# The quantised feed-forward of layer 1: two passes of 8 tiles become one pipeline of 16

### Which function is being tuned?

```python
def _weight_quant(w):
    scale = 1.0 / jnp.clip(jnp.mean(jnp.abs(w)), 1e-05)
    wq = jnp.clip(jnp.round(w * scale), -1.0, 1.0) / scale
    return w + jax.lax.stop_gradient(wq - w)

def _act_quant(x):
    scale = 127.0 / jnp.clip(jnp.max(jnp.abs(x), axis=-1, keepdims=True), 1e-05)
    xq = jnp.clip(jnp.round(x * scale), -128.0, 127.0) / scale
    return x + jax.lax.stop_gradient(xq - x)

def _bitlinear(x, w):
    return jnp.einsum('bsi,oi->bso', _act_quant(x), _weight_quant(w))
gate = jax.nn.silu(_bitlinear(x, w_gate))
up = _bitlinear(x, w_up)
return _bitlinear(gate * up, w_down)
...
x = x + _L1_ffn_ref(_layernorm(x, axis=-1), L1_ffn_w_gate, L1_ffn_w_up, L1_ffn_w_down)
```

### What was edited?

The weight block and the loop are replaced by one block over all 16 tiles. The weights' absolute sums are taken on ACT, one weight matrix at a time, and so is the first of the rounding passes over them. The four input groups are normalised and quantised inside the steps of the pipeline, the first group beside the preparation of the weights; ACT does the scaling and rounding pass of an input group and DVE the cast. The rounding of the hidden tile is one pass instead of two, on DVE for even tiles and on ACT for odd ones. On PE a step now turns the hidden tile before the gate and up products and makes the down products after them. ACT copies the turned hidden tile between its two silu passes.

```diff
-    T = 8
+    T = TILES
...
+    STATS, APPLY, PEAK, QUANT, TURN, KEEP = -6, -5, -4, -3, -2, -1
...
-                    link = chain(dve, link_sem)
...
-                    for i in range(3):
-                        ins = nc.vector.tensor_reduce(sums[:, i:i + 1], raws[i][:], AX_X, ALU.add,
-                                                      apply_absolute_value=True)
-                    ins.then_inc(sums_ready, 1)
-                    dve.wait_ge(sum_done, 1)
-                    link(nc.vector.tensor_scalar(mean[:], ps_sum[:], 1.0 / (INNER * DIM), QUANT_MIN, ALU.mult, ALU.max))
-                    link(nc.vector.reciprocal(inv_mean[:], mean[:]))
-                    for i, w in enumerate((wg, wu, wd)):
-                        r = raws[i]
-                        link(nc.vector.tensor_scalar(r[:], r[:], inv_mean[:, i:i + 1], 1.0, ALU.mult, ALU.min))
-                        nc.vector.tensor_scalar(r[:], r[:], -1.0, ROUND, ALU.max, ALU.add).then_inc(rounded, 1)
...
+                def gate_up(t):
+                    g, i = divmod(t, GROUP)
+                    if i == 0:
+                        pe.wait_ge(sem["xqT_ready"], g + 1)
+                    if t == 0:
+                        pe.wait_ge(sem["w_cast"], 2)
+                        pe.wait_ge(sem["mean_ready"], 3)
+                    for n in range(HALF):
+                        u = t * HALF + n
+                        if u >= 2:
+                            pe.wait_ge(sem["h_ready"], u - 1)
+                        for w, ps in ((wg, psG), (wu, psU)):
...
+                        ins.then_inc(sem["up_done"], 1)
+
+                def down(t):
+                    pe.wait_ge(sem["hq_ready"], t + 1)
...
+                    ins.then_inc(sem["h_turned"], 1)
+
+                def down_products(t):
+                    pe.wait_ge(sem["hqT_ready"], t + 1)
...
+                    for k in range(KI):
+                        ins = nc.tensor.matmul(psD[t % 2][:, 0:DIM], hqT[:, t % 2, k, :], wd[:, k * DIM:(k + 1) * DIM],
+                                               start=(k == 0), stop=(k == KI - 1))
+                    ins.then_inc(sem["down_done"], 1)
...
+                pe.wait_ge(sem["consts"], 1)
+                for i in range(3):
+                    pe.wait_ge(sem["summed"], i + 1)
+                    nc.tensor.matmul(ps_sum[i][:, 0:1], ones[:], sums[:, i:i + 1], start=True, stop=True).then_inc(sem["sum_done"], 1)
+                for step in range(STATS, T + LAG + 1):
+                    if 0 <= step - LAG < T:
+                        down(step - LAG)
+                    if 0 <= step < T:
+                        gate_up(step)
+                    if 0 <= step - LAG < T:
+                        down_products(step - LAG)
+                    if (g := due(step, TURN)) is not None:
+                        turn_group(g)
...
+                def absolute_sum(i):
+                    nc.scalar.activation(absolute[:], raws[i], ACT.Abs, accum_out=sums[:, i:i + 1]).then_inc(sem["summed"], 1)
+                    act.wait_ge(sem["summed"], i + 1)
+
+                def round_weight(i):
+                    act.wait_ge(sem["mean_ready"], i + 1)
+                    nc.scalar.activation(raws[i], raws[i], ACT.Identity, bias=round_up[:],
+                                         scale=inv_mean[:, i:i + 1]).then_inc(sem["w_rounded"], 1)
+
+                def cast_weight(i):
+                    act.wait_ge(sem["w_limited"], i + 1)
+                    nc.scalar.activation((wg, wu, wd)[i][:], raws[i], ACT.Copy, bias=-ROUND).then_inc(sem["w_cast"], 1)
+
+                act.wait_ge(sem["consts"], 1)
+                absolute_sum(0)
+                absolute_sum(1)
+                round_weight(0)
+                round_weight(1)
+                absolute_sum(2)
+                for step in range(STATS, T + LAG + 1):
+                    d = step - LAG
+                    if 0 <= step < T:
+                        for n in range(HALF):
+                            u = step * HALF + n
+                            act.wait_ge(sem["up_done"], u + 1)
+                            if u >= 2:
+                                act.wait_ge(sem["h_ready"], u - 1)
+                            nc.scalar.activation(sg[:, u % 2, :], psG[u % 2][:], ACT.Silu,
+                                                 scale=gs[:, step:step + 1]).then_inc(sem["silu_done"], 1)
+                            if n == 0 and 0 <= d < T:
+                                act.wait_ge(sem["h_turned"], d + 1)
+                                if d >= 2:
+                                    act.wait_ge(sem["down_done"], d - 1)
+                                nc.scalar.copy(hqT[:, d % 2, :, :],
+                                               psT[1][:].rearrange("p (k t) -> p k t", k=KI)).then_inc(sem["hqT_ready"], 1)
+                    elif 0 <= d < T:
+                        act.wait_ge(sem["h_turned"], d + 1)
+                        act.wait_ge(sem["down_done"], d - 1)
+                        nc.scalar.copy(hqT[:, d % 2, :, :],
+                                       psT[1][:].rearrange("p (k t) -> p k t", k=KI)).then_inc(sem["hqT_ready"], 1)
+                    if (g := due(step, QUANT)) is not None:
+                        act.wait_ge(sem["speed_ready"], g + 1)
...
+                            act.wait_ge(sem["xq_ready"], g)
+                        for i in range(GROUP):
+                            t = g * GROUP + i
+                            ins = nc.scalar.activation(v[:, i, :], xn[:, i, :], ACT.Identity, bias=round_up[:],
+                                                       scale=speed[:, t:t + 1])
+                        ins.then_inc(sem["v_ready"], 1)
+                        if g == 0:
+                            cast_weight(0)
+                            cast_weight(1)
+                            round_weight(2)
+                            cast_weight(2)
+                    if (g := due(step, KEEP)) is not None:
+                        act.wait_ge(sem["x_turned"], g + 1)
+                        nc.scalar.copy(xqT[:, g % 2], psT[0][:].rearrange("p (k t) -> p k t", k=KD)).then_inc(sem["xqT_ready"], 1)
+                    if 0 <= step - 1 < T:
+                        t = step - 1
+                        if by_scalar(t):
+                            act.wait_ge(sem["hspeed_ready"], t + 1)
+                            nc.scalar.activation(h[:, t % 2, :], h[:, t % 2, :], ACT.Identity, bias=round_up[:],
+                                                 scale=hspeed[:, t:t + 1]).then_inc(rounded_by[1], 1)
+                        act.wait_ge(rounded_by[by_scalar(t)], rounded_before(t, by_scalar(t)))
...
-                    turn_group(0)
-                    for t in range(T + LAG):
-                        if t < T:
-                            if t % GROUP == 0:
-                                pe.wait_ge(sem["xqT_ready"], t // GROUP + 1)
-                            gate_up(t)
-                            if t % GROUP == 0 and t + GROUP < T:
-                                turn_group(t // GROUP + 1)
-                        if t >= LAG:
-                            down(t - LAG)
-
...
-                    for t in range(T + LAG):
-                        if t < T:
-                            if t >= 2:
-                                dve.wait_ge(sem["hq_ready"], t - 1)
-                            product(t)
-                            quantise(t)
-                        if t >= LAG:
-                            add(t - LAG)
-            s.again()
+                            act.wait_ge(sem["h_turned"], t - 1)
+                        nc.scalar.activation(hq[:, t % 2, :], h[:, t % 2, :], ACT.Copy, bias=-ROUND).then_inc(sem["hq_ready"], 1)
...
+                def limit_weight(i):
+                    dve.wait_ge(sem["w_rounded"], i + 1)
+                    nc.vector.tensor_scalar(raws[i], raws[i], ROUND - 1.0, ROUND + 1.0, ALU.max,
+                                            ALU.min).then_inc(sem["w_limited"], 1)
...
+                def quantise_input(g):
+                    dve.wait_ge(sem["v_ready"], g + 1)
+                    if g:
+                        dve.wait_ge(sem["x_turned"], g)
+                    nc.vector.tensor_scalar(xq[:], v[:], -ROUND, None, ALU.add).then_inc(sem["xq_ready"], 1)
...
+                def quantise(t):
+                    hh, at = h[:, t % 2, :], slice(t, t + 1)
+                    dve.wait_ge(sem["h_ready"], (t + 1) * HALF)
+                    link(nc.vector.tensor_reduce(hpeak[:, at], hh, AX_X, ALU.max, apply_absolute_value=True))
+                    link(nc.vector.tensor_scalar(hpeak[:, at], hpeak[:, at], QUANT_MIN, None, ALU.max))
+                    link(nc.vector.reciprocal(hspeed[:, at], hpeak[:, at]))
+                    nc.vector.tensor_scalar(hspeed[:, at], hspeed[:, at], 127.0, None, ALU.mult).then_inc(sem["hspeed_ready"], 1)
+                    if not by_scalar(t):
```

(145 more changed lines are left out.)

92 lines of the change are left out of this document (added).

### Where does the old version spend its time?

One profiled execution on the slowest core, in us unless ns is written; L12 is line 12 of the kernel. 1 busy time (PEld: TensorE's weight loads), 2 busy tenths in 40 slices (PEclk: granted clock), 3 DMA queues, 4 the chain that ended last, 5 costly groups with the idle time before them and its releaser, 6 DMA issues. The chain is left out here.

```text
span 2501.7 us, 38221 instructions
## 1 busy us (share of the span) xinstructions
PE 1832.7 (73%) x13038; PEld 1445.6 (58%) x13038; DVE 1512.7 (60%) x4130; ACT 1092.0 (44%) x2288; POOL 646.1 (26%) x513
## 2 busy tenths in 40 slices
PE   3988657883745458746888597687868878489997
PEld 2555457882432224425555476455647756389997
DVE  2655455663568756755767554577755422578886
ACT  0433315660124436734655433465643233156664
POOL 1000014763530010004333011333301111045553
PEclk8988858996886668968999799799989989589999
DMA  2000018873100010010000000100010010367773
GB/s 92 14 7 4 19 47 221 193 164 99 42 21 0 0 42 15 6 39 36 1 1 1 36 0 1 38 1 1 1 36 1 0 57 34 126 209 222 230 225 79
DMA packets 51708, 147.83 MB, mean 59 GB/s; under 512 B 10824, under 2 KB 25680, under 8 KB 47440
## 3 DMA queue, kind: packets, MB, share of 16 engines
q1 hardware_dynamic: 33872, 121.50, 14.3%
q0 software_dynamic: 17664, 24.13, 5.7%
HBM read 124.63 MB, written 20.97 MB: 58 GB/s over the span
## 5 line engine op out<-in xcount | busy, mean ns | idle before, releaser
L1795 DVE TENSOR_TENSOR f_weights_low<-f_weights_raw,f_weights_high 128x1024 fp32r<-128x1024 f32 (+2 forms) x115 | 171.4, 1491 | 71.4 <-ACT f_weights_high L1714 70.7
L1672 PE MATMUL f_bank<-f_x_high,f_weights_high 128*128 128x256 f32 x690 | 205.7, 298 | 10.3 <-DVE f_weights_low L1795 5.5
L1672 PE MATMUL f_bank<-f_x_low,f_weights_high 128*128 128x256 f32 x690 | 201.3, 292 | 0.0
L1672 PE MATMUL f_bank<-f_x_high,f_weights_low 128*128 128x256 f32 x690 | 200.8, 291 | 0.0
L1563 POOL DMA_INDIRECT f_rows_got<-rows,f_source x92 | 136.5, 1484 | 131.5 <-DVE f_target L1879 89.6
L351 ACT ACTIVATE x_probsT<-x_scores_turned 128x768 f32<-128x768 f32 (+1 forms) x128 | 98.8, 772 | 160.6 <-PE x_scores_turned L304 80.4
L506 ACT ACTIVATE a_probs<-a_masked,a_negmax 128x128 f32<-128x128 f32 (+1 forms) x256 | 113.3, 444 | 123.5 <-DVE a_negmax L494 120.6
L1714 ACT CAST f_weights_high<-f_weights_raw 128x1024 fp32r<-128x1024 f32 (+2 forms) x115 | 145.2, 1264 | 6.4 <-DMA f_weights_raw<-in_L_experts 5.3
L1672 PEld LDWEIGHTS f_bank<-f_x_high,f_weights_high 128*128 128x128 f32 x690 | 138.8, 201 | 11.4 <-issue 6.9
L1672 PEld LDWEIGHTS f_bank<-f_x_low,f_weights_high 128*128 128x128 f32 x690 | 138.9, 201 | 0.0
L1672 PEld LDWEIGHTS f_bank<-f_x_high,f_weights_low 128*128 128x128 f32 x690 | 138.5, 201 | 0.0
(11 more groups left out here) (442 smaller groups left out, 5661.4 us busy)
## 6 DMA issues: line engine op xcount, KB each, us to landing
f_weights_raw<-in_L_experts SPq DMA_DIRECT2D x23, 1408.0 KB, 6.8
f_weights_raw<-in_L_experts SPq DMA_DIRECT2D x23, 768.0 KB, 5.9
f_weights_raw<-in_L_experts SPq DMA_DIRECT2D x23, 514.0 KB, 3.9
f_weights_raw<-in_L_experts SPq DMA_DIRECT2D x23, 512.0 KB, 4.7
x_ctxT<-in_ctxT SPq DMA_DIRECT2D x36, 256.0 KB, 2.7
f_wqkv<-in_L_wqkv SPq DMA_DIRECT2D x3, 1536.0 KB, 6.3
rows<-f_ln_out SPq DMA_DIRECT2D x8, 512.0 KB, 2.7
w_ffn_weights<-in_L_ffn SPq DMA_DIRECT2D x4, 768.0 KB, 4.4
```

What stands on the lines that cost most here:

```text
L1672: ins = nc.tensor.matmul(bank[:, f % 2 * BLOCK:(f % 2 + 1) * BLOCK], a[b % 2][:, at:at + P], m[:, b % 2, k, :], start=(k == 0 and i == 0), ...
L1795: nc.vector.tensor_tensor(wL[b % 2][:, columns], raw[b % 2][:, columns], wH[b % 2][:, columns].bitcast(F32), ALU.subtract).then_inc(sem["w ...
```

### How fast was the old version?

| what | value |
|---|---|
| time, median of 3 | 2505.41 us (2499.5 to 2508.57) |
| the profiled execution's own time | 2503.6 us |
| span of the profiled execution | 2501.7 us |
| PE, DVE, ACT busy over the span | 1832.7, 1512.7, 1092.0 us |
| PE busy from 728 to 904 us, which holds the stage | 82.96 us of 176, granted clock 0.69 |
| DVE busy in the same stretch | 129.93 us |
| ACT busy in the same stretch | 67.32 us |

### What did the forecast say?

The stage runs alone between barriers, so its savings count in full; a ring through ACT and PE sets its steps. Gains of 10 and 26.9 less 10 make about 27 us, so 2478 us, 2466 to 2491 in 8 cases of 10.

### What happened to the run time?

New time over old: 0.9899, so faster.

| | before | after |
|---|---|---|
| time, median | 2505.76 us (2499.5 to 2508.57, 4 runs) | 2478.52 us (2473.07 to 2489.09, 4 runs) |
| ratio to before, 95% interval | 1 | 0.9899 [0.9877, 0.9921] |
| the stage, from DVE's first memset to the end of its last add to x | 167.8 us | 146.4 us |
| start of the stage to the first gate product | 33.2 us | 22.6 us |
| silu of tile 0 to silu of tile 15 | 119.0 us | 110.6 us |

What follows compares the result with a forecast made beforehand.

Steps and rivals of the forecast that it cites:

- second head: Between the two runs of 8 tiles: drain, barrier and new input preparation cost 26.9 us, and all of it goes.
- the longer steps: In the tile pipeline: steps grow from 6.14 to 6.8 us, a loss of 0.65 us over 15 steps, 10 us.
- The first head: Stage start to first gate product: 33.1 us falls to 23 with normalisation beside weight sums, a gain of 10.
- a ring that sets the step: In each tile's step: ACT's work and PE's turning and first half of gate and up make 6.2 to 7.5 us.
- the input work at 0.7 us a tile on ACT: Inside the tile steps: input groups add about 0.7 us to ACT's 4.0 us a tile; DVE takes them in too.
- The predicted terms, 10 + 26.9 - 10: Over the stage: gains of 10 at the first start and 26.9 between halves, less 10 in steps, about 27 us.
- Sharing the rounding pass with ACT: In the tile steps: DVE loses one rounding pass of 0.75 us and half of another; ACT takes half a pass.
- The way to the other side: In the steps: low clock and queued ACT casts and copies make 9.5 us, losing 50 us: 2519 us; slower 0.02.

### Why was the prediction right?

The predicted time was 2478 us, and 2478.52 us was measured, within the range. But the sum that led there gave the largest cause no gain. It counted more for the second head, and a smaller loss for the longer steps, than the runs show.

**The main cause** is the new order of work on PE and ACT inside a step. Put on the kernel before by itself, it shortened the stage from 167.8 to 150.4 us, that is by 17.4 of the 21.4 us that the whole change gains there, and the kernel to 0.9937 [0.9914, 0.9960] of its time. Taken out of the changed kernel, it left 0.9976 [0.9955, 0.9997], with a stage of 163.5 us. Before, PE turned a hidden tile and then waited for ACT to copy it (34.3 us over the 16 tiles) with the next tile's gate and up behind that wait. Now gate and up fill it, and ACT makes the copy between its two silus. With the order alone the wait for the copy was 13.4 us, but PE then waited 19.4 us to turn, so its waits hardly shrank in sum. What shrank is PE's busy time from the first gate product on, from 78.5 to 66.6 us for the same products, at a granted clock of 0.79 instead of 0.73. In the kernel before, the steps from tile 5 to 6 and from 11 to 12 ran wholly at the full clock and took 5.40 us, the step from tile 3 to 4 at a granted 0.73 took 7.33 us, with the same wait of 2.18 us for the copy in it as in the step from tile 5 to 6. With the order alone the steps from tile 2 to 7 ran at the full clock and took 4.7 to 5.2 us. So a good part of the order's gain comes together with the higher clock; the two were not separated. The edit moved PE's products and ACT's copy together; which of the two does more was not tried either.

**The first head**, from the start of the stage to the first gate product, was said to shrink from 33 to 23 us, since normalising runs beside the weight sums and ACT has a chain of about 22 us. It took 22.6 us, a gain of 10.6 us, and ACT was busy for 20.5 us of it: right in size and reason. Every kernel that kept the change's weight part had 22.6 us there, and the kernel before with only the new order 33.6 us. This is the second part of the gain, but not a free one. With the change's weights, input work and rounding, and the old order in two halves, the stage took 163.8 us, only 4.0 less than before: 10.6 us from the first head and 8.3 us between the halves stand against tiles that took 17.3 us longer from silu to silu.

**The second head**, the drain, barrier and new start between the two halves of 8 tiles, was said to fall away, 26.9 us. Between the silus of tiles 7 and 8 the time did go from 33.3 to 5.8 us. But joining the halves is not worth that. With the changed kernel run as two halves, and all else kept, the stage took 152.8 us instead of 146.4: joining gains 6.4 us. It hides 18.3 us between the halves, but the next inputs then sit in the steps of the first eight tiles, which take 57.1 us from first to last silu instead of 46.3. Of this, 6.1 us lie in one step, in which PE waits to turn an input group, as told below. With the old order joining gained nothing (163.8 and 163.5 us).

**The steps** were said to grow from 6.14 to 6.8 us, a loss of 10 us. They took 110.6 / 15 = 7.37 us, a loss of 15 x 1.23 = 18.5 us. The forecast had taken the chain of ACT's cast, PE's turning with gate and up, and ACT's silu as a ring that sets the step, of 6.2 to 7.5 us; 7.37 lies inside that, but for other reasons. This step of the prediction failed in two ways. It took PE's turning, which stands between ACT's cast and the next silu in the new order, for a cost, and gave the new order no gain. And it put the input work at 0.7 us a tile on ACT, where most of the price was on PE: in three steps PE stood with the turning of an input group at the head of its queue, waiting for DVE's cast, while products that could run stood behind it. Such a step took 10.3 to 12.1 us. (A fourth, from tile 1 to 2, took 10.8 us because ACT's cast of a hidden tile stood behind its scaling of an input group.) With that turning put one step later, behind gate and up, the stage took 131.7 us, 14.7 less, with a step of 96.2 / 15 = 6.4 us.

Worked out between the same points, the stage gained 10.65 us in the first head, 0.41 to the first silu, 8.42 from the first tile's silu to the last's, and 1.94 in the last drain, 21.4 us in all. The predicted terms, 10 + 26.9 - 10, make 27: they miss 8.5 us that the steps lost and 3.0 us that the first head and the drain gave beyond the forecast. The medians differ by 27.2 us, with an interval 11 us wide that holds both sums. So that the forecast came within a microsecond is luck, and in part so is the rough size: without the gain of the new order, which the sum left out, the kernel would have gained next to nothing (0.9976). With the heads and the steps changed as forecast and the old order kept, the stage gained 4.3 us, not the 27 that had been added up.

**Sharing the rounding pass with ACT** was counted as relief for DVE. With all of it on DVE the stage took 141.9 us in its one trace, 4.5 less, though the kernel's ratio of 0.9916 [0.9889, 0.9943] can't be told from the changed kernel's. ACT's pass takes 1.24 us against DVE's 0.75 us, and stands ahead of the cast that PE waits for. The Trainium skill, ScalarE: Activation LUTs, section "What ACT_TABLE_LOAD costs", says that each pointer operand of an activation adds about 93 ns; the traces agree, since the pass with two such operands took 1.24 us and the cast of the same shape without them 1.06 us, 0.18 us apart; the two also write different types, fp32 and bf16.

**The way to the other side** that had been named, steps of 9.5 us with a low clock, came near only in the kernel with the old order in the joined pipeline, whose steps took 127.8 / 15 = 8.5 us at a granted clock of 0.76.

### What carries over to other kernels?

When an engine turns or copies something for another engine and then waits for it in order, look at what stands behind that wait in its queue. If independent work stands there, moving it ahead of the wait can be worth more than hiding a whole prologue: in the changed kernel 17.1 us against 6.4. And when input work is folded into the steps of a pipeline, place each piece where its producer is sure to be done; one transposition queued a step too early cost 14.7 us, more than twice what joining the two halves had gained.

### What did the runs show that was not expected?

The parts do not add. With the old order, joining the halves was worth 0.3 us, with the new order 6.4 us, and undoing both cost 17.4 us rather than 17.1 + 6.4.

The same products ran at different clocks. From the first gate product on, 0.73 of the full clock was granted before, 0.80 with the change, 0.79 with the order alone and 0.88 with the turning put later. It does not simply follow the sum of PE's waits: in the changed kernel with the old order PE waited 49.0 us before its down products, against 34.3 before the change, and was granted 0.76. In the changed kernel, after a wait of 6.50 us, PE ran at the low level, 1.2 GHz (granted 0.50), and two gate matmuls took 1.06 us; at the high one, 2.4 GHz, they took 0.59 or 0.60. So a wait that is taken off can return more than its own length: putting the turning later took 13.7 us off PE's wait for the input casts, and the stage got 14.7 us shorter, although PE's wait to turn hidden tiles grew from 24.8 to 29.9 us. How much of the gains is the clock was not separated.
